# First cross attention of a two-layer decoder: the path of k set one quad ahead of the path of q, and the quad maximum and negation moved ahead of the squares of q

## The reference, cut to the stage that changes

Two decoder layers work on x of 16 blocks of 128 tokens by 256. The change lies in the cross attention of the first layer: 16 heads of 128, RMS norm on q and on k, softmax over the 128 context tokens of the same block, and an output projection. Its result is added to x, and a layer norm of the new x feeds the next stage.

## Time and profile before

| what | value |
|---|---|
| median of three runs | 1473.34 us |
| profiled execution's own time | 1474.75 us |
| its span in the trace | 1472.9 us |
| PE busy over the span | 1342.9 us (91%) |
| DVE busy over the span | 1049.7 us (71%) |
| 450 to 500 us (inside this stage): PE, DVE, ACT, POOL busy | 49.18, 44.35, 33.56, 31.82 us of 50 |
| granted PE clock from 200 to 600 us | 1.00 |

### The profile page before, as it was taken

One profiled execution on the slowest core, in us unless ns is written; L12 is line 12 of the kernel. 1 busy time (PEld: TensorE's weight loads), 2 busy tenths in 40 slices (PEclk: granted clock), 3 DMA queues, 4 the chain that ended last, 5 costly groups with the idle time before them and its releaser, 6 DMA issues. The chain is left out here.

```text
span 1472.9 us, 28146 instructions
## 1 busy us (share of the span) xinstructions
PE 1342.9 (91%) x7986; PEld 1062.6 (72%) x7986; DVE 1049.7 (71%) x3484; ACT 795.3 (54%) x2289; POOL 635.1 (43%) x628
## 2 busy tenths in 40 slices
PE   5887899999999999789879999789999999987996
PEld 2565677777777777678757676568888888865885
DVE  5887688888888888758768888444546556466565
ACT  3344566666666666466357777455555555432230
POOL 4442566666666666335424434111221322324455
PEclk9999899999999999999979999899999999998998
DMA  7002000000000000190099100340000100002455
GB/s 256 27 0 88 4 7 7 4 4 5 5 4 5 5 4 5 37 327 31 0 328 336 65 2 2 104 131 1 15 1 1 34 12 5 27 1 80 142 151 205
DMA packets 57619, 90.82 MB, mean 62 GB/s; under 512 B 5408, under 2 KB 52000, under 8 KB 56096
## 3 DMA queue, kind: packets, MB, share of 16 engines
q1 hardware_dynamic: 53680, 79.06, 16.7%
q0 software_dynamic: 3840, 10.56, 2.0%
HBM read 76.95 MB, written 46.86 MB: 84 GB/s over the span
## 5 line engine op out<-in xcount | busy, mean ns | idle before, releaser
L2131 POOL TENSOR_TENSOR arena_odd<-arena_odd,work 128x512 f32<-128x512 f32 x64 | 66.4, 1038 | 235.9 <-DVE work L2064 235.8
L1986 ACT ACTIVATE arena_odd<-arena_odd,work 128x128 f32<-128x128 f32 x256 | 99.6, 390 | 118.1 <-DVE work L2055 118.1
L1027 ACT ACTIVATE work<-bank,work 128x128 f32<-128x128 f32 x256 | 113.6, 454 | 58.1 <-DVE work L1117 58.1
L1077 DVE CUSTOM_DVE_ANT_0 work<-work 128x128 f32<-128x128 f32 x512 | 127.5, 303 | 14.2 <-ACT work L1015 6.3
L1923 PE MATMUL bank<-work,arena_odd 128*128 128x256 f32 x512 | 121.2, 379 | 1.4 <-ACT arena_odd L1993 1.4
L929 PEld LDWEIGHTS bank<-ident,work 128*128 128x128 f32 x768 | 88.5, 141 | 43.5 <-issue 43.5
L929 PE MATMUL bank<-ident,work 128*128 128x128 f32 x768 | 106.6, 275 | 4.8 <-POOL work L1214 2.1
L2049 DVE TENSOR_TENSOR arena_odd<-bank,arena_odd 128x512 f32<-128x512 f32 x64 | 44.2, 691 | 93.7 <-PE bank L1899 93.6
L1923 PEld LDWEIGHTS bank<-work,arena_odd 128*128 128x128 f32 x512 | 96.4, 189 | 17.4 <-ACT arena_odd L1993 2.7
L1890 PE MATMUL bank<-h_parts,fold_qk_parts 128*128 128x512 f32 x384 | 104.0, 407 | 4.1 <-DVE h_parts L2034 4.1
L1614 POOL TENSOR_TENSOR work<-work 128x512 f32<-128x512 f32 x64 | 67.8, 1081 | 91.7 <-DVE work L1649 91.7
(11 more groups left out here) (296 smaller groups left out, 3823.1 us busy)
## 6 DMA issues: line engine op xcount, KB each, us to landing
h_rows<-in_pad_rows SPq DMA_DIRECT2D x16, 2080.0 KB, 32.4
work<-h_rows SPq DMA_DIRECT2D x48, 130.0 KB, 2.3
x_resid<-in_x SPq DMA_DIRECT2D x4, 512.0 KB, 6.1
arena_even<-in_L_xattn_Wq SPq DMA_DIRECT2D x1, 2048.0 KB, 7.7
arena_even<-in_L_xattn_Wo SPq DMA_DIRECT2D x1, 2048.0 KB, 16.7
arena_odd<-in_L_ffn_w_gate_up SPq DMA_DIRECT2D x1, 2048.0 KB, 9.8
arena_odd<-in_wqT SPq DMA_DIRECT2D x1, 2048.0 KB, 8.8
arena_odd<-in_L_xattn_Wo SPq DMA_DIRECT2D x1, 2048.0 KB, 11.2
```

The costliest lines, as they stand in the source:

```text
L1027: a = nc.scalar.activation(prob[:, q % 2, h, :], bank[b_S][:, h * P:h * P + P], ACT.Exp, bias=nmx[:, g:g + 1], scale=rq[:, g:g + 1], accum ...
L1077: t = nc.vector.tensor_tensor_reduce(junk[:, h, :], v, v, 1.0, 0.0, ALU.mult, ALU.add, ssq[:, QUAD * q + h:QUAD * q + h + 1])
L1986: a = nc.scalar.activation(prob[:, u % 4, h, :], prob[:, u % 4, h, :], ACT.Exp, bias=nmx[:, u % 4, h:h + 1], accum_out=z[:, u % 4, h:h + 1])
```

```diff
@@ -976,14 +976,14 @@
                     for q in range(NQ):
                         run = runner(i, on, q)
                         run(0, project_k)
-                        run(0, project_q)
-                        run(1, scores)
-                        run(2, transpose_p)
-                        run(0, transpose_q)
-                        run(3, project_y)
-                        run(2, weigh)
-                        run(0, transpose_k)
-                        if q == 0 and on[2]:
+                        run(1, project_q)
+                        run(2, scores)
+                        run(3, transpose_p)
+                        run(1, transpose_q)
+                        run(4, project_y)
+                        run(3, weigh)
+                        run(1, transpose_k)
+                        if q == 1 and on[2]:
                             pe.wait_ge(qT_sb, NQ * i + 1 if on[0] else NQ * NB)
                             norm_transpose(pe, s, i - 2, bank[b_qT])
                 pipeline(pe, 2, body)
@@ -1042,16 +1042,16 @@
 
                     for q in range(NQ):
                         run = runner(i - 1, on[1:], q)
-                        if q == 1 and on[3]:
+                        if q == 2 and on[3]:
                             norm_store(act, s, i - 3, bank[b_qT])
                         run(0, copy_k)
-                        run(0, copy_q)
-                        if q == 3 and on[0]:
-                            high_h(i)
-                        run(2, copy_pT)
-                        run(0, copy_qT)
-                        run(1, exps)
-                        run(2, copy_oT)
+                        run(1, copy_q)
+                        if q == 0 and on[1]:
+                            high_h(i - 1)
+                        run(3, copy_pT)
+                        run(1, copy_qT)
+                        run(2, exps)
+                        run(3, copy_oT)
                 pipeline(act, 3, body)
 
             @block.vector
@@ -1079,7 +1079,7 @@
                     t.then_inc(done, 1)
 
                 def sum_k(n, q):
-                    dve.wait_ge(q_ms, NQ * n + q)
+                    wait_past(dve, q_ms, NQ * n + q - 1)
                     dve.wait_ge(k_sb, NQ * n + q + 1)
                     sum_squares(k_tok, ssq_k, k_sum, q)
 
@@ -1089,7 +1089,7 @@
                     nc.vector.tensor_scalar(msq_k[:, quad(q)], ssq_k[:, quad(q)], 1.0 / DH, LN_EPS, ALU.mult, ALU.add).then_inc(k_ms, 1)
 
                 def sum_q(n, q):
-                    dve.wait_ge(k_ms, NQ * n + q + 1)
+                    dve.wait_ge(k_ms, min(NQ * n + q + 2, NQ * NB) if isinstance(n, int) else NQ * n + q + 2)
                     dve.wait_ge(q_sb, NQ * n + q + 1)
                     sum_squares(q_tok, ssq_q, q_sum, q)
 
@@ -1167,31 +1167,31 @@
 
                     for q in range(NQ):
                         run = runner(i - 1, on[1:], q)
-                        if q == 3 and on[2]:
-                            norm_mv(dve, s, i - 2)
-                        if q == 3 and on[2]:
-                            norm_var(dve, s, i - 2)
-                        run(3, low_o)
+                        if q == 0 and on[3]:
+                            norm_mv(dve, s, i - 3)
+                        if q == 0 and on[3]:
+                            norm_var(dve, s, i - 3)
+                        run(4, low_o)
                         run(0, sum_k)
                         run(0, mean_k)
-                        run(0, sum_q)
-                        run(1, maxima)
-                        run(0, mean_q)
-                        run(1, negate)
+                        if q == 0 and on[1]:
+                            low_h(i - 1)
+                        run(2, maxima)
+                        run(2, negate)
+                        run(1, sum_q)
+                        run(1, mean_q)
+                        if q == 1 and on[3]:
+                            norm_apply(dve, s, i - 3)
                         if on[2]:
                             quantise(i - 2, q)
-                        if q == 3 and on[0]:
-                            low_h(i)
-                        if q == 2 and on[2]:
+                        if q == 3 and on[2]:
                             n = i - 2
                             dve.wait_ge(o_used, NQ * n + NQ)
                             nc.vector.tensor_tensor(x[:, ds(n), :], x[:, ds(n), :], b_y[:, 0:D].unsqueeze(1), ALU.add).then_inc(s.x_new, 1)
-                        if q == 2 and on[2]:
+                        if q == 3 and on[2]:
                             norm_bn(dve, s, n)
-                        if q == 0 and on[3]:
-                            norm_apply(dve, s, i - 3)
-                        run(0, copy_kT)
-                        run(1, invert)
+                        run(1, copy_kT)
+                        run(2, invert)
                 pipeline(dve, 3, body)
 
             @block.gpsimd
@@ -1221,13 +1221,13 @@
                 def body(i, on):
                     for q in range(NQ):
                         run = runner(i, on, q)
-                        run(2, scale_p)
-                        if q == 3 and on[1]:
-                            norm_rstd(pool, s, i - 1)
+                        run(3, scale_p)
+                        if q == 0 and on[2]:
+                            norm_rstd(pool, s, i - 2)
                         run(0, root_k)
                         run(0, norm_k)
-                        run(0, root_q)
-                pipeline(pool, 1, body)
+                        run(1, root_q)
+                pipeline(pool, 2, body)
 
 
         def stage3(c, blocks):
```

## The result

The changed kernel took 1500.24 us (median of four runs, 1494.60 to 1501.16) against 1473.28 us before: ratio 1.0172, 95% interval 1.0144 to 1.0199. It is slower by about 27 us; 1460 us were forecast. The profiled execution took 1499.34 us, with a span of 1497.5 us.

What follows compares the result with a forecast made beforehand. It took PE to bound the stage, with about 17 us of waiting. From 1473.3 us, 15 us won and 2 us lost at the fill gave about 1460 us, with 1455 to 1470 us to hold 8 times in 10.

Steps and rivals of the forecast that it cites:

- a dense quad of PE: Cross-attention stage: the shortest quad, matmuls without a gap, is 6.75 us; with the norm's two transposes a block is 27.2 us.
- three waits of PE: PE's transpose of k, first projection of q and transposes of normed x wait, about 17 us in all, 15 to go.
- fill and drain: Pipeline one quad deeper: the fill costs 1 to 3 us rather than 6.75; the chain behind the last q stays as long.
- The third: PE's transposes of the normed x wait for norm_apply, queued behind quantise on DVE; the change puts norm_apply ahead of quantise.
- No engine gets more work: Whole stage: the change only moves steps and adds work to no engine; no size given.
- The maximum ahead of the squares starts the exponentials earlier, which frees ACT: DVE's maximum ahead of the squares of q starts the exponentials earlier, freeing ACT for its copies; no size given.
- The way to the other side: DVE stops at the maximum for the scores, loses 0.4 us a quad, PE follows: about 1478 us; slower by over 0.2%: 0.06.

## Why the prediction was wrong

The prediction: a dense quad of PE is 6.75 us, the loop lost about 17 us to three waits of PE, the change would win 15 of them, fill and drain would cost 2, and the time would be 1460 us. Measured were 1500.24 us, ratio 1.0172 (1.0144 to 1.0199).

**The main cause.** DVE was held off by POOL in instructions that it could not spare, and became the engine that the loop goes by. In every quad POOL scales k for 1.04 to 1.14 us, and in the changed kernel DVE's squares of q, or the negation of the maximum, stand in that microsecond. Between 250 and 550 us one of them started there in each of 40 quads, and none was done before POOL: a square of 0.28 us took 1.12 us, a negation of 0.16 us took 1.03 us. On average a square went from 302 to 397 ns. Before, it was the small mean of q that fell there (740 ns instead of 170 on average), held off although it has one input only. On top, the negation now reads the maximum, and the mean the squares, straight behind it, so that they start about 0.2 us later each. From the first square of k to the end of the group DVE took 4.58 us against 3.67 us in one quad, and 4.6 to 4.8 against 3.4 to 3.9 us in four in turn. DVE's waiting for others fell from some 20 us to under 6 us in 250 us, and with that it set the pace: 30.0 us a block against 28.5 us. With the maximum and the negation set ahead of the squares of q alone, in the kernel before, the kernel took 1506.11 us. With POOL scaling only 4 of the 128 columns of each head of k, all else as changed, it took 1459.27 us. How the cost divides between the held-off instructions and the lost overlap wasn't separated; with the scaling short PE was dense although the second stayed.

The Trainium skill, page "SBUF — State Buffer", section "Who interferes with whom", says that a DVE instruction with two SBUF inputs contends with a GpSimd (POOL) instruction that reads SBUF, and that the order of issue decides who blocks. For the scaling of k the trace agrees: a square, which has two inputs and started behind POOL's instruction, ended 0.15 us behind it, and POOL's instruction, started 0.04 us behind a square, took 1.14 us instead of 1.04. For POOL's powers over 4 columns it doesn't: squares beneath them kept their 0.28 to 0.29 us, and there the measurement decides.

**"A dense quad is 6.75 us, a dense block 27.2."** Right. Every kernel measured has quads of 6.75 us, and the two in which POOL scaled 4 columns of k ran at 27.2 us a block.

**"Three waits of PE make up the loss, and the change acts on all three."** Right for two: the transpose of k no longer waited for POOL (the longest wait ahead of PE's transposes of p, q and k fell from 0.8 to 0.3 us), nor the first projection of q for low_h. The third grew from 0.39 to 0.71 us, because norm_apply came late in a DVE that was behind. And a new wait came: the scores waited for DVE's copy of the transposed k and started 3.18 and 2.59 us behind the projection of k in two of four quads, against 2.25 us in a dense one. The 15 us that were to be won did not come even with DVE's old sequence kept: the stage then took 468.7 us against 472.4 us before, 3.7 us less.

**"No engine gets more work."** This is the step that failed. It counted instructions; the DVE time of squares, mean and negation was not a constant of theirs but hung on what POOL did at that moment. In its place the runs showed a DVE that took 0.9 to 1.0 us more a quad. The sign stood in the trace before: a mean of q over 4 columns that took 740 ns, while the mean of k, the same kind of instruction and size, took 170 ns. That was a hold-off by POOL, harmless to the squares only because they stood ahead of it.

**"The maximum ahead of the squares starts the exponentials earlier, which frees ACT."** ACT's wait for the negation did fall, from 30.2 to 6.9 us in 250 us, and it bought nothing: with the scaling of k short, the maximum ahead and the old sequence took the same time within their spread (1459.27 and 1461.76 us).

**"Fill and drain cost 1 to 3 us."** Somewhat too much. Over 16 of its steady blocks the stage took 17.2 us before (472.4 us, blocks of 28.45) and 17.9 us with DVE's old sequence in the changed kernel (468.7 us, blocks of 28.17), 0.7 us more; with the scaling of k short it was 16.4 and 17.5 us. In the changed kernel itself it was 12.0 us, as the first and last quads did not stretch like the rest.

**The way to the other side.** The prediction's strongest case for a slower kernel named DVE, at 1478 us, but by the wrong means: DVE stopping at the maximum until the scores are there. That wait was 3.0 us in 250 us, about 0.1 us a quad. It gives no sum for its 1478 us: its 0.4 us in each of 64 quads, on top of 1460 us, would be about 1486 us. The chance of 0.06 for slower was far too small for an engine busy 44.35 of 50 us whose order was being changed.

**A second miss.** With DVE's old sequence put back in the changed kernel 1458 us were expected and 1477.77 us measured: POOL then held off the mean of q again (844 ns), and the negation and the exponentials waited behind it, ACT 50.0 us in 250 us. With the scaling of k short as well, it was 1461.76 us. So in the changed kernel the same hold-off kept PE from dense quads in either sequence. That does not show that the forecast gain was k's extra quad to give: these kernels spare POOL most of its work on k, PE had waited for that work in the kernel before, and the kernel before was not run with the short scaling.

**Outside the stage.** 19.0 us of the 24.6 us between the two profiled spans lie in the stage; 5.2 us lie in unchanged stages behind it, where the granted clock in one stretch of 50 us was 0.80 instead of 0.90. Why it was granted less there isn't known; the kernels with DVE's other sequences show 0.80 or 0.90 at the same place too, without a rule that these runs would settle.

## What to carry to other kernels

Before moving steps on DVE, look for one whose time is far over that of its like (here 740 against 170 ns), see what POOL does at that moment, and ask which instruction will stand there after the move: a small one that nobody waits for is the best one to have there. Count the new order's pairs in which a step reads the result of the one straight ahead of it. And where an engine is busy 44 of 50 us, a prediction that frees another engine must first show that this one can follow.

## What the runs showed of the hardware

POOL's power over 4 columns takes as long as its scaling of 512 (1.01 to 1.25 us against 1.04), but it does not hold DVE's squares off: before, squares from 485.32 to 485.96 ran at 0.28 to 0.29 us beneath a power from 485.15 to 486.26. Nor was low_o, with one input in PSUM and one in SBUF, held off: it took its 0.69 us from 490.15 while POOL scaled p from 489.99 to 491.03. Nor was a tensor_scalar over a single column, input and output in SBUF: in the changed kernel norm_var took its 0.15 us from 498.63 while POOL scaled p from 498.50 to 499.54. The mean of q, a tensor_scalar over 4 columns, was held each time beneath the scaling of k in the kernel before. The hold-off works the other way too: POOL's scaling of k took 1040 ns in the median before, and 1194 ns with the sequence maximum, squares, negation, mean, where it began beneath squares: a square that started 0.01 us behind it (466.30 and 466.29) kept its 0.29 us, and POOL took 1.20.
